# RWKV block and mixture of experts: two norms without means, squares on ScalarE, a smaller router product, and another order of stage A

## What was changed

The columns of Wo are centred once at the start, so that the product with Wo has no mean over its 256 outputs and x1 keeps the mean of x. The second norm then needs only a sum of squares, and the third takes its mean from the first norm of the same chunk (`nmx`, four chunks deep). Both sums of squares are made by ScalarE, 128 x 256 at a time; `bn_stats` and `bn_aggr` stay for the first norm and for stage C. The constants that went by DRAM to stage C fall away. The router multiplies the high part by high and low weights side by side (20 columns) and the low part by the high weights (10 columns); VectorE adds the two when it reads them. The sigmoid of the shared gate becomes an exponential and a reciprocal. Each half of a product has a bank of its own choice and a wait of its own. The four engines' loops and the order of the DMA issues in stage A are put in another order, over 36 iterations of TensorE where there were 35.

```diff
-        pA, pB, pC, pD = PS[0:2], PS[2:4], PS[4:6], PS[6:8]
+        pK = [PS[5], PS[0]]
+        pV = [PS[6], PS[4]]
+        pR = [PS[4], PS[3]]
+        pO = [PS[3], PS[0]]
+        pG = [PS[6], PS[1]]
+        pU = [PS[2], PS[3]]
+        pN = [PS[7], PS[4]]
+        pT1 = [PS[5], PS[0]]
+        pT2 = [PS[7], PS[1]]
+        pRT, pRK = PS[5], PS[5]
...
 # GpSimd
+            def scale_o(m):
+                pool.wait_ge(s_sqo, n(m, NT, NT))
...
+                g.tensor_scalar(var[:, 1, :], sq[:, 0, :], 1.0 / D, EPS, ALU.mult, ALU.add).then_inc(s_va[1], 1)
+                pool.wait_ge(s_va[1], m + 1)
+                g.tensor_tensor(rstd[:, 1, :], var[:, 1, :], mhalf[:, :], ALU.pow).then_inc(s_rs[1], 1)
...
-            for i in range(-2, NCH + 2):
+            for i in range(NCH + 3):
+                if on(i - 3):
+                    scale_h2(i - 3)
...
                 if on(i - 2):
-                    scatter(i - 2, 1)
-                if on(i - 1):
...
-                    norm_scale(1, i - 1)
...
-                    norm_scale(2, i - 1)
-                if on(i + 2):
...
-                    norm_scale(0, i + 2)
-                if on(i - 1):
-                    scatter(i - 1, 0)
+                    scale_o(i - 2)
+                if on(i):
+                    scale_in(i)
+                if on(i - 3):
+                    scatter(i - 3, 0)
+                    scatter(i - 3, 1)
 # ScalarE
+            def squares_o(m):
...
+                for j in range(NT):
+                    act.wait_ge(s_O, n(m, 2, j // 2 + 1))
...
+                    A.activation(sqo[:, 0, j % 2, :], o_tile(j), ACT.Square, accum_out=sq[:, 0, j:j + 1]).then_inc(s_sqo, 1)
+
+            def squares_h2(m):
+
+                act.wait_ge(s_x1, n(m, NT, NT))
+                act.wait_ge(s_nb[0], m + 1)
...
+                    A.activation(sqo[:, 1, j % 2, :], x1[:, j, :], ACT.Square, bias=nmx[:, m % 4, j:j + 1],
+                                 accum_out=sq[:, 1, j:j + 1]).then_inc(s_sqh, 1)
...
-            for i in range(-2, NCH + 1):
+            for i in range(NCH + 4):
+                if on(i - 1):
+                    own_exp(i - 1)
+                    v_out(i - 1)
+                if on(i - 2):
+                    squares_o(i - 2)
+                if i == NCH + 1:
+                    experts_high(EORDER[4:7])
+                if on(i - 1):
+                    alpha(i - 1)
+                    beta(i - 1)
+                if on(i - 3):
+                    routed_exps(i - 3)
+                    gate_weight(i - 3)
+                if on(i):
+                    x_normed(i)
+                A.preload_act_table(ACT.Silu)
+                if on(i - 3):
+                    gate(i - 3)
+                if on(i - 1):
+                    r_tanh(i - 1)
+                if on(i):
+                    turned_high(i)
                 A.preload_act_table_set("natural_log_exp_and_others")
...
+                    reciprocal(i - 1)
+                if on(i - 2):
+                    squares_h2(i - 2)
+                if i == NCH + 1:
+                    experts_high(EORDER[7:E])
+                if on(i - 4):
+                    shared_out(i - 4)
+                if on(i - 1):
+                    rw_high(i - 1)
+                if i == NCH + 0:
+                    experts_high(EORDER[0:4])
                 if on(i):
+                    k_out(i)
+                if on(i - 2):
+                    h2_normed(i - 2)
+                if on(i - 3):
+                    shared_high(i - 3)
+                if on(i - 2):
+                    h2_high(i - 2)
 # VectorE
-            def stats_o(m):
-                dve.wait_ge(s_O, m + 1)
-                stats(1, m, o_tile)
-
-            def stats_h2(m):
-                dve.wait_ge(s_x1, n(m, NT, NT))
-                stats(2, m, lambda j: x1[:, j, :])
...
-                V.tensor_copy(lg[:, :, :], pD[0][:, 0:NT * RW].rearrange("p (j e) -> p j e", j=NT)).then_inc(s_ro, 1)
+                parts = pRT[:, 0:NT * 2 * RW].rearrange("p (j s e) -> p j s e", j=NT, s=2)
+                V.tensor_reduce(lg[:, :, :], parts.rearrange("p j s e -> p j e s"), AX_X, ALU.add).then_inc(s_ro, 1)
...
+            for i in range(NCH + 3):       # the new order, in short (all of it new or moved):
+                # h2_low(i-3) stats_in(i) own_value(i-1) route(i-3) residual(i-2) place, weights(i-3)
+                # sums, weighed, denominator(i-1) turned_low(i) weighed_sums, numerator, gated, receptance(i-1)
+                # shared(i-3) receptance_low(i-1) running_max, step_up(i) shared_low(i-3)
 # TensorE
             def router_product(m):
...
                 for j in range(NT):
-                    ins = product(pD[0][:, j * RW:(j + 1) * RW],
-                                  [((h2h[:, a, j * P:(j + 1) * P], h2l[:, a, j * P:(j + 1) * P]),
-                                    (rwh[:, a, :], rwl[:, a, :])) for a in range(H)])
+
+                    at = slice(j * P, (j + 1) * P)
+                    both = pRT[:, j * 2 * RW:(j + 1) * 2 * RW]
+                    for a in range(H):
+                        mm_(both, h2h[:, a, at], rwp[:, a, :], start=(a == 0), stop=False)
+                    for a in range(H):
+                        ins = mm_(both[:, 0:RW], h2l[:, a, at], rwp[:, a, 0:RW], start=False, stop=(a == H - 1))
                 ins.then_inc(s_rt, 1)
...
-            for i in range(-1, NCH + 2):   # keys(i) out_product(i-1) values(i) down(i-2) receptances(i)
-                                           # T2(i-1) T1(i+1) router, gate, ranks, up(i-1)
+            for i in range(NCH + 4):       # half products, each with waits of its own; in short:
+                # out(i-2, 1) router(i-3) up(i-3, 0) gate(i-3, 0) gate(i-3, 1) ranks(i-3)
+                # r(i-1, 0) r(i-1, 1) T1(i, 0) T1(i, 1) down(i-4, 0) down(i-4, 1) up(i-3, 1)
+                # k(i, 0) k(i, 1) v(i, 0) v(i, 1) T2(i-2, 0) T2(i-2, 1) out(i-1, 0)
```

More of the change, by code:

```diff
@@ L176, in rwkv_moe @@
         NP = len(loads)
+        EORDER = list(range(E))
         s_const = sem("s_const")
@@ L289, in rwkv_moe @@
         NPL = 7
-        W_SUM, W_CWT, W_CW, W_SG = range(1, 5)
-        NWT = 4
+        W_SUM, W_CWT, W_SG, W_CW = range(2, 6)
+        NWT = 5
         NCONST = 15
@@ L359, in _ @@
                     sp.dma_start(xin[:, :, :], x_v[0]).then_inc(s_x, 16)
-            for i in range(-1, NCH + 2):
-                if 1 <= i <= E:
-                    raw = wel[:, (i - 1) * 1024:i * 1024].bitcast(F32)
-                    for k, src in enumerate((w1[i - 1], w2[i - 1])):
+            sp.wait_ge(s_wl, NP)
+            sp.dma_start(x1[:, :, :], x_v[0]).then_inc(s_xr, 16)
+            for i in range(NCH + 6):
+                if i % 2 == 0 and i // 2 < E:
+                    raw = wel[:, i // 2 * 1024:(i // 2 + 1) * 1024].bitcast(F32)
+                    for k, src in enumerate((w1[i // 2], w2[i // 2])):
@@ new lines, in _ @@
+                if 0 < i - 3 < NCH:
+                    sp.wait_ge(s_st1, 16 * (i - 3))
+                    sp.wait_ge(s_h2, n(i - 3 - 1, NT, NT))
+                    sp.dma_start(x1[:, :, :], x_v[i - 3]).then_inc(s_xr, 16)
+                if on(i - 3):
+                    sp.wait_ge(s_x1, n(i - 3, NT, NT))
+                    sp.dma_start(x1_a[i - 3], x1[:, :, :]).then_inc(s_st1, 16)
+                if 0 < i < NCH:
+                    sp.wait_ge(s_nx, n(i - 1, NT, NT))
+                    sp.dma_start(xin[:, :, :], x_v[i]).then_inc(s_x, 16)
@@ L550, in _, with experts_high @@
             copy(all_of(wdh), flat(dl)[:, 0:H * D]).then_inc(s_wh, 1)
-            def experts_high():
+            def experts_high(es):
                 act.wait_ge(s_we, 32 * E)
-                for e in range(E):
+                for e in es:
                     cols = slice(e * 1024, (e + 1) * 1024)
@@ L641, in h2_normed, with o_tile @@
                                  scale=rstd[:, 2, j:j + 1]).then_inc(s_h2, 1)
+            def o_tile(j):
+                return pO[j // 2][:, (j % 2) * D:(j % 2 + 1) * D]
+            def squares_o(m):
+                if m:
+                    act.wait_ge(s_va[1], m)
+                for j in range(NT):
+                    act.wait_ge(s_O, n(m, 2, j // 2 + 1))
+                    if n(m, NT, j) >= 2:
+                        act.wait_ge(s_sqo, n(m, NT, j) - 1)
+                    A.activation(sqo[:, 0, j % 2, :], o_tile(j), ACT.Square, accum_out=sq[:, 0, j:j + 1]).then_inc(s_sqo, 1)
+            def squares_h2(m):
+                act.wait_ge(s_x1, n(m, NT, NT))
+                act.wait_ge(s_nb[0], m + 1)
+                if m:
+                    act.wait_ge(s_va[2], m)
+                for j in range(NT):
+                    if n(m, NT, j) >= 2:
+                        act.wait_ge(s_sqh, n(m, NT, j) - 1)
+                    A.activation(sqo[:, 1, j % 2, :], x1[:, j, :], ACT.Square, bias=nmx[:, m % 4, j:j + 1],
+                                 accum_out=sq[:, 1, j:j + 1]).then_inc(s_sqh, 1)
```

(180 more changed lines are left out.)

282 lines of the change are left out of this document (104 added, 178 removed).

## The computation

```python
# x: (8, 2048, 256) float32; D = 256, E = 8 experts, top 2
norm = lambda x: (x - x.mean(-1)) / sqrt(x.var(-1) + 1e-5)

def attn(x):                        # x is normed
    last = x shifted by one token
    k, v, r = [(x*m + last*(1-m)) @ W.T for m, W in ((mk, Wk), (mv, Wv), (mr, Wr))]
    wkv = log-space recurrence over the tokens (decay exp(time_decay), bonus time_first)
    return (wkv * sigmoid(r)) @ Wo.T

def ffn(x):                         # x is normed
    probs = softmax(x @ router_w);  topw, topi = top_k(probs, 2)
    routed = sum over the 2 of topw * (silu(x @ w1[e]) @ w2[e])
    shared = (silu(gate) * up) @ shared_down       # gate, up = halves of x @ shared_gate_up
    return routed + sigmoid(x @ shared_gate_w) * shared

x = x + norm(attn(norm(x)))
return x + norm(ffn(norm(x)))
```

## Baseline

| | |
|---|---|
| time, median of 3 runs | 2164.69 us (2158.16 to 2166.98) |
| the profiled execution | 2169.09 us, span 2167.3 us |
| busy over the span | TensorE 79%, VectorE 76%, ScalarE 56%, GpSimd 45% |
| stage A | to about 1370 us |
| stage B | about 1390 to 1940 us |
| stage C | to the end |

### Its profile

How to read it: one execution, slowest core, us unless ns; L and a number is a source line. 1 busy time by engine, 2 the same in 40 slices (tenths; PEclk the granted TensorE clock), 3 DMA queues, 4 the chain that set the end, 5 groups by cost and what they waited for, 6 DMA issues and landing times.

```text
span 2167.3 us, 35048 instructions
## 1 busy us (share of the span) xinstructions
PE 1705.5 (79%) x10021; PEld 1470.3 (68%) x10021; DVE 1647.8 (76%) x4073; ACT 1214.7 (56%) x2006; POOL 985.3 (45%) x1112
## 2 busy tenths in 40 slices
PE   4889989988988998988988986689999999950000
PEld 3777777777777877777777775688888888850000
DVE  4888887787787788778888766567777777758777
ACT  4565575565565665656666655456665666632332
POOL 1353543543443443444443443244444444446565
PEclk9998998998998998998998887699999999985555
DMA  2132231222222222222222212464444444448996
GB/s 83 54 105 89 99 106 64 91 80 69 90 80 70 78 92 70 77 91 72 76 94 70 65 66 70 129 206 139 141 140 134 141 141 139 138 173 345 388 378 261
DMA packets 148940, 270.62 MB, mean 125 GB/s; under 512 B 21712, under 2 KB 92752, under 8 KB 148752
## 3 DMA queue, kind: packets, MB, share of 16 engines
q1 hardware_dynamic: 123504, 197.31, 27.8%
q0 software_dynamic: 25248, 71.07, 9.1%
HBM read 144.37 MB, written 123.94 MB: 124 GB/s over the span
## 4 chain that ended last, share of the span: by engine, by line
PE 37%; DVE 25%; issue 10%; POOL 9%; DMA 6%; ACT 5%; another core or an unknown queue 5%; SPq 1%; DVEq 0%; POOLq 0%; ACTq 0%
PE PS L1198 14%; PE PS L1391 9%; PE PS L1371 9%; DVE bst L821 7%; PE PS L1349 5%; DVE st L891 3%; POOL d_xd L486 3%; DMA al<-d_y 2%; POOL rstd L475 2%; POOL var L472 2%; DVE x L868 2%; ACT L697 2%; DVE st L879 2%; DVE mv L826 2%
## 5 line engine op out<-in xcount | busy, mean ns | idle before, releaser
L486 POOL DMA_INDIRECT d_xd<-h2n,ixs x256 | 273.6, 1069 | 535.4 <-DVE sgw L1004 445.3
L1198 PE MATMUL PS<-hTh,wqh 128*128 128x512 f32 x768 | 306.1, 399 | 9.3 <-DVE hTl L928 9.3
L1198 PE MATMUL PS<-hTl,wqh 128*128 128x512 f32 x768 | 305.7, 398 | 0.0
L1198 PE MATMUL PS<-hTh,wql 128*128 128x512 f32 x768 | 305.2, 397 | 0.0
L472 POOL TENSOR_SCALAR var<-mv 128x4 f32<-128x4 f32 x128 | 114.3, 893 | 313.4 <-DVE mv L826 309.3
L1198 PEld LDWEIGHTS PS<-hTh,wqh 128*128 128x128 f32 x768 | 146.0, 190 | 41.9 <-issue 5.9
L475 POOL TENSOR_TENSOR rstd<-var,mhalf 128x4 f32<-128x4 f32 x128 | 169.2, 1322 | 10.7
L1198 PEld LDWEIGHTS PS<-hTh,wql 128*128 128x128 f32 x768 | 145.4, 189 | 35.4
L1198 PEld LDWEIGHTS PS<-hTl,wqh 128*128 128x128 f32 x768 | 145.6, 190 | 31.6
L516 POOL DMA_INDIRECT d_y<-xin,ixb x90 | 86.7, 964 | 114.0 <-DVE xin L1138 96.7
L1198 PE MATMUL PS<-h2h,wgh 128*128 128x512 f32 x256 | 134.1, 524 | 0.0
(11 more groups left out here) (297 smaller groups left out, 5951.3 us busy)
## 6 DMA issues: line engine op xcount, KB each, us to landing
xin<-in_L_attn_x SPq DMA_DIRECT2D x32, 512.0 KB
x<-in_L_attn_x SPq DMA_DIRECT2D x32, 512.0 KB, 3.9
d_x<-x SPq DMA_DIRECT2D x32, 512.0 KB, 2.9
d_ys<-ysh SPq DMA_DIRECT2D x32, 512.0 KB, 2.9
kk<-d_xd SPq DMA_DIRECT2D x34, 272.0 KB
vv<-d_xd SPq DMA_DIRECT2D x34, 272.0 KB
tr<-d_xd SPq DMA_DIRECT2D x34, 272.0 KB
dl<-d_xd SPq DMA_DIRECT2D x33, 272.0 KB
```

Of the source, the lines that this page charges most:

```text
L486: g.indirect_dma_start(d_xd, bass.IndirectOffsetOnAxis(ap=ixs[:, k:k + 1], axis=0), h2n[:, j, :], None).then_inc(s_sct, 16)
L1198: ins = mm_(out_ap, l, r, start=(k == 0), stop=(k == len(todo) - 1))
```

## A guess before measuring

The prediction took TensorE to pace stage A, though not full. Chunks going from 40.75 to 37 us save 32 x 3.75 = 120 us, less about 15 us for the deeper pipeline: 2165 - 105 = 2060 us, 80% range 1980 to 2145.

## On the chip

Faster: a run takes 4.0% less time than it did.

The changed kernel takes 2077.92 us (median of 8, 2066.99 to 2081.49), against 2164.38 us (median of 8) for the kernel before in the same series: a ratio of 0.960, 95% interval 0.958 to 0.962. On a second chip the ratio was 0.962 (0.956 to 0.968). The profiled execution took 2077.47 us, its span 2075.1 us.

The account below looks back on a forecast made before the run.

Parts of the forecast that it names:

- 4 us per chunk, put in for limits of VectorE and ScalarE: Stage A: with VectorE and ScalarE both near 29 us, a chunk of 37 us was expected, not about 33.
- TensorE paces the stage: Stage A: TensorE, busy 454 of 500 us, sets the 40.75 us chunk but isn't full; 3.8 us are waits.
- Waits taken off TensorE: Stage A: bank by bank waits and chunks spread over one more step cut into 3.8 us of waits per chunk.
- forecast floor of about 33: TensorE's chunk in stage A without waits, router matmuls and half speed: 37.0 - 1 - 3.3, about 33 us.
- The clock: Stage A: granted clock 0.92 read as full and half speed mixed, 6.5 us per chunk at half; 3.3 us taken off.
- Eight router matmuls fewer: Router on TensorE: 8 of 24 matmuls removed per chunk, worth about 1.6 us.
- The statistics taken off VectorE: Two norms' statistics, 4.6 us per chunk, leave the chain to the router; ScalarE gains 4.7 us of squares.
- The danger that I named: ScalarE's squares wait ahead of `k`, `v` and exponentials, delaying the recurrence: 43 us per chunk, about 2235 us; slower given 0.12.
- The deeper pipeline, 15 us: Stage A: a pipeline one step deeper costs about 15 us, set against the 120 us saved over 32 chunks.

## Review

### Why the prediction came out near, and where its steps failed

The prediction was 2060 us, 1980 to 2145, faster; 2077.9 us were measured. The chunk was forecast at 37 us and takes 37.45. Several of the steps that led there missed all the same, and part of the closeness is luck: 4 us per chunk, put in for limits of VectorE and ScalarE, turned out to be a wait that the order of two calls makes.

**The main cause is the new order of the loops, with the banks that go with it.** With the statistics on VectorE and 24 router matmuls again, so that of the change only the order, the banks with their waits, the means left out and the sigmoid by an exponential remained, the kernel took 2015.7 us against 2121.5 us for the kernel before on that chip, a ratio of 0.949. With the squares on ScalarE and the router in 16 matmuls but the old order, pairs of banks and waits, it took 2110.8 us, 0.995. Banks and order weren't tried apart.

**"TensorE paces the stage": right for half of the chain only.** TensorE was busy 91% of the time, but one chunk of the old chain of waits, 40.75 us, has 20.6 us of it, from the router to the end of the Wo product (735.80 to 756.35). Another 2.4 us pass until VectorE starts on that product, which no run explains, and 17.8 us are short steps of VectorE and GpSimd. In the old order the second norm of one chunk stood inside the recurrence of the next: statistics, GpSimd's scale, residual, statistics, and then the weighed values and their sums. The new order handles the residual of a chunk one step later, when its scale is already there: VectorE's wait for it went from 31.2 us in 1000 to none. One chunk of the chain is now 26 us of TensorE and 11 us of ScalarE and VectorE. The Trainium skill, page "Perfetto Trace Analysis", section "Identifying the Most-Contended Engine", says that TensorE's busy share in matmuls is not a good measure of how close a kernel is to roofline; no run here measures that distance. What the runs do show is that 22 us more of router matmuls in 900 us of the new order left the time as it was (2075.98 against 2075.63 us on one chip).

**Waits taken off TensorE: missed.** Its idle time per chunk was 84.8/900 x 41.10 = 3.9 us and is 98.6/900 x 37.45 = 4.1 us. Three waits became one, at the ranks (the matmuls that count each token's place within its expert): they need VectorE's routing, which stands behind `own_value`, a step of the recurrence that waits for ScalarE's last exponential. With the two exchanged the kernel took 1940.0 us, 0.915 of the kernel before, and TensorE's idle time fell to 0.5 us per chunk (13.0 of 800 us, of a chunk of 33.37 us). What did fall in the change is busy time, from 37.2 to 33.35 us per chunk, to the forecast floor of about 33. That floor was sized well, as the chunk of 33.37 us with the calls exchanged shows; the 4 us that the forecast added to it for limits of VectorE and ScalarE were there as 4.1 us of the wait at the ranks.

**The clock: right in kind, but only half of the loss went.** The forecast took the granted clock of 0.92 for a mix of full and half speed and gave back all of the loss, 3.3 us per chunk. Before, the router followed a wait, and its 24 matmuls ran from 735.80 to 740.17 us, in the windows of 2 us at a granted clock (the seventh figure behind the stretch, counts in brackets left out) of 0.70 and 0.50; the first gate matmuls then started 0.43 us apart. After, the 16 follow the Wo product without a wait and take 1.70 us (739.95 to 741.65) at 1.00. One window of before and one of after:

```profile
737.80:739.80 2.00, 2.00 (x11) 2.00 (x11) 0.38 (x1) 0.00 (x0) 0.00 (x0) 0.50 0.03 8
...
738.75:740.75 2.00, 2.00 (x21) 2.00 (x20) 1.90 (x9) 2.00 (x6) 0.00 (x0) 1.00 0.00 0
```

The half level (1.2 GHz instead of 2.4) now shows after the wait at the ranks, from 750.75 to 752.75 us. The mean granted clock of the stage rose from 0.91 to 0.95. An estimate from these two: 0.09 x 41.10 = 3.7 us of each chunk were lost before and 0.05 x 37.45 = 1.9 us after, so about 1.8 of the 3.9 us by which busy time fell. The eight router matmuls make 0.9 us of it; the rest wasn't told apart. The Trainium skill, "TensorE: Matmul & The Clock Gate", section "Wait — 56ns, not 53.3ns?", gives 427 and 216 ns from start to start for 512 columns at the two levels; the trace agrees at the half level, 0.43 us, and shows 0.23 us at the full one.

**Eight router matmuls fewer, "about 1.6 us" per chunk: off the path.** They are worth 0.9 us of busy time per chunk, and the wait at the ranks is 0.9 us longer without them (98.6 against 76.6 us in 900). On one chip the kernel with 24 took 2075.98 us, with 16 2075.63 us.

**The statistics taken off VectorE: the wrong sign.** I counted 4.6 us per chunk removed and about as much added to ScalarE with no harm. In the new order ScalarE's squares for the second norm stand between `v` and the exponentials, in the chain that ends at the ranks: 1.5 us per chunk (740.32 to 741.79). VectorE waits there 160 us in 1000 and has the room. With the statistics of both norms back on VectorE the kernel was 45.6 us faster (2015.7 against 2061.3 us, one chip, both with 24 router matmuls), and the chunk 1.8 us shorter. In the old order the statistics that VectorE lost came back as waits for the scale (3.5 us per chunk, 1.3 before) and for the high part of ScalarE's turned `h2` (`h2h`, 3.7 us, none before). The danger that I named, squares that hold up ScalarE's program, is real, but smaller than the gain.

**The deeper pipeline, 15 us: too small.** The first router product came 17.0 us later, and the way from the last one to the experts took 9.6 us more. These 26.6 us stand against 113.3 us saved between (120 were forecast) and 5.5 us saved behind.

### What to carry to other kernels

An engine that is busy for 91% of a stage need not pace all of it: follow one period through the chain of waits, look up in the program what a link without an engine's name waits for, count what each engine holds of the period, and only then price what a change removes. When work moves to an engine with room, what counts is whether it lands inside the period's chain there; the 25% of the time that ScalarE was free after the change didn't help a row of its instructions in program order. After a reordering look for the engine whose only wait has one releaser, and ask whether the instruction ahead of the releaser waits for something that it doesn't need. Here that was an exchange of two calls, and worth more than the whole change: on one chip the kernel took 2121.5 us before, 2061.3 us with the change (the router still in 24 matmuls), 1940.0 us with the change and the exchange.

### What the runs showed of the hardware that was not expected

A square with a sum is two instructions on ScalarE: 416 ns and 240 ns for the read from PSUM, 493 and 187 ns from SBUF; they overlap, so four from PSUM, whose durations add up to 2.6 us, hold the engine 1.5 us (740.32 to 741.79).

The same kernel, with 24 router matmuls, took 2061.3 us on one chip and 2076.0 us on another, with stage A equal within 0.2 us (1160.3 and 1160.5 us from the first to the last router product). In the two traces stage B, from the first to the last matmul with `weh`, took 507.7 and 529.4 us. That isn't shown to be the chip alone: in the four kernels run on the first of these two chips the same stretch took 504.4 to 523.3 us. The kernel before differed by 37 us between the two chips (2121.5 and 2158.1 us). Ratios of different chips therefore can't be set beside each other to a per cent: doing so would have put 1.4% down to the router.
